# Attention with 16 heads of 16: two heads share one PSUM bank for the products with the values

**Trace summary.** How to read it: one execution, slowest core, us unless ns; L and a number is a source line. 1 busy time by engine, 2 the same in 40 slices (tenths; PEclk the granted TensorE clock), 3 DMA queues, 4 the chain that set the end, 5 groups by cost and what they waited for, 6 DMA issues and landing times.

```text
span 912.5 us, 13799 instructions
## 1 busy us (share of the span) xinstructions
PE 780.8 (86%) x4418; PEld 503.0 (55%) x4418; DVE 679.8 (75%) x1303; ACT 477.6 (52%) x828; POOL 257.4 (28%) x241
## 2 busy tenths in 40 slices
PE   5687886679999998999997999898899997999880
PEld 2555664435555555555555545684555555567670
DVE  4999999669889889998885649855888886444225
ACT  0021112228878877788783465725788883322220
POOL 0615426443555570024200446410001000000304
PEclk9799999779999999999999999999999999999995
DMA  8301101531132132111104100037511110000323
GB/s 271 112 1 46 47 1 46 182 126 46 63 106 73 61 121 101 33 39 29 35 14 139 46 1 1 20 94 257 170 58 58 53 36 1 1 1 3 126 99 98
DMA packets 50899, 64.18 MB, mean 70 GB/s; under 512 B 4320, under 2 KB 42432, under 8 KB 50592
## 3 DMA queue, kind: packets, MB, share of 16 engines
q1 hardware_dynamic: 49792, 61.44, 20.7%
q0 software_dynamic: 768, 2.10, 0.7%
q10 hardware_dynamic: 288, 0.00, 0.0%
HBM read 40.46 MB, written 19.92 MB: 66 GB/s over the span
## 4 chain that ended last, share of the span: by engine, by line
PE 57%; DVE 21%; ACT 10%; issue 7%; POOL 2%; DMA 1%; ACTq 0%; SPq 0%; POOLq 0%; DVEq 0%
PE psum L574 38%; PE psum L783 15%; ACT R L1180 5%; DVE R L248 4%; DVE R L256 4%; DVE R L1451 3%; ACT R L1065 3%; PE psum L805 2%; DVE small L1607 1%; DVE R L1677 1%; POOL R L2008 1%; DVE X L1425 1%; DVE stats L1418 1%; DVE X L1413 1%; POOL slot_in L2003 1%
## 5 line engine op out<-in xcount | busy, mean ns | idle before, releaser
L1180 ACT ACTIVATE R<-R,negm 128x1024 f32<-128x1024 f32 (+4 forms) x256 | 213.3, 852 | 27.9 <-DVE negm L1523 15.4
L783 PE MATMUL psum<-ident_s,R 128*128 128x128 f32 x1344 | 191.7, 275 | 24.8 <-ACT R L1065 13.8
L783 PEld LDWEIGHTS psum<-ident_s,R 128*128 128x128 f32 x1344 | 154.9, 141 | 72.9 <-ACT R L1180 45.9
L1065 ACT ACTIVATE R<-psum 128x512 f32<-128x512 f32 (+3 forms) x273 | 140.7, 521 | 91.5 <-PE psum L574 45.5
L1536 DVE COPY R<-psum 128x512 f32<-128x512 f32 (+1 forms) x192 | 122.8, 640 | 3.2 <-PE psum L783 2.9
L574 PE MATMUL psum<-qks 96*128 96x512 bf16 (+3 forms) x384 | 115.1, 355 | 3.4 <-DVE R L1703 1.8
L574 PE MATMUL psum<-R,vst 128*32 128x512 f32 x768 | 102.1, 604 | 0.0
L1934 POOL COPY vst<-R 128x128 f32<-128x128 f32 (+2 forms) x64 | 18.1, 285 | 294.4 <-PE psum L574 231.9
L1526 DVE CUSTOM_DVE_ANT_0 R<-psum,R 128x1024 f32<-128x1024 f32 x64 | 77.9, 1219 | 20.3 <-issue 11.9
L574 PEld LDWEIGHTS psum<-qks 96*128 96x128 bf16 x384 | 32.3, 98 | 81.5 <-DVE negm L1526 51.7
L574 PE MATMUL psum<-R,ident_s 128*128 128x256 f32 x256 | 63.3, 410 | 16.0 <-DVEq L1414 8.8
(11 more groups left out here) (285 smaller groups left out, 1281.7 us busy)
## 6 DMA issues: line engine op xcount, KB each, us to landing
qks<-q_parts SPq DMA_DIRECT2D x64, 96.0 KB
qks<-k_parts SPq DMA_DIRECT2D x32, 192.0 KB
R<-in_W SPq DMA_DIRECT2D x2, 2048.0 KB, 8.3
qks<-k_parts SPq DMA_DIRECT2D x32, 96.0 KB
q_parts<-R SPq DMA_DIRECT2D x7, 384.0 KB, 2.6
R<-in_ctxT SPq DMA_DIRECT2D x1, 2048.0 KB, 9.3
R<-in_attn_mask SPq DMA_DIRECT2D x1, 2048.0 KB, 8.8
q_parts<-R SPq DMA_DIRECT2D x7, 256.0 KB, 3.0
```

The source lines that it names most:

```text
L783: m = pe.transpose(ps[bank][:, k * P:k * P + P], prob_of(p, j)[:, (k0 + k) * P:(k0 + k) * P + P], ident[:])
L1065: return act.activation(o, i, ACT.Copy)
L1180: act.activation(prob_of(p, j)[:, 0:w], tneg[j % 4][:, 0:w], ACT.Exp, bias=negm[:, j % 4:j % 4 + 1], scale=-1.0).then_inc(sg("exped"), 1)
```

**Old kernel.**

| | us |
|---|---|
| median of 3 runs | 913.82 (910.6 to 914.27) |
| profiled execution | 914.28, span 912.5 |
| PE busy in 280 to 330 us (full passes) | 47.09 of 50 |
| PE busy in 330 to 380 us (full passes) | 46.00 of 50 |
| PE busy in 680 to 730 us (short passes) | 46.46 of 50 |
| DVE busy in the same three stretches | 44.42, 45.70, 42.69 |
| ACT busy in the same three stretches | 41.17, 39.40, 42.84 |
| granted clock of PE in the same three stretches | 1.00 |
| L1065, ACT copy of the bank (work<-psum), x64 in all, mean | 0.598 |
| L805, PE transposes back, x256 in all | 38.6 busy |
| L1544, DVE sum of the four parts, mean | 0.436 |

**Task.**

```python
# cross attention with an additive mask, layer 0 (2 batches, 512 queries, 1024 keys, 16 heads of 16)
scores = jnp.einsum('bhqd,bhkd->bhqk', qh, kh) / np.sqrt(hd)
scores = scores + attn_mask
scores = jnp.where(key_padding_mask[:, None, None, :], NEG_INF, scores)
attn = jax.nn.softmax(scores, axis=-1)
out = jnp.einsum('bhqk,bhkd->bhqd', attn, vh)
out = out.transpose(0, 2, 1, 3).reshape(B, Tq, H * hd)
...
# attention of layer 1: the same with a causal mask, 512 queries and 512 keys, 16 heads of 16
```

**Change tried.** Head s of a pair now writes only column groups 2s and 2s+1 of bank 6, and the blocks of 128 keys alternate between the two. The four matmuls of one `values` call, which had four column groups, have two. The bank is copied out, turned back and summed once per pair, after both heads. `osum` and `rden` are laid out by pairs, and the normalising multiplication at the end of a pass is four instructions in place of one.

```diff
--- before.py
+++ after.py
@@ -88,8 +88,8 @@
             return upT[:, n, D:FI] if base < 6 else (work[0], work[1], attTf)[n % 3]
 
         otT = work[0]
-        osum = sb("osum", [P, QT, H, HD + 1])
-        rden = sb("rden", [P, QT, H])
+        osum = sb("osum", [P, H // 2, 2 * QT, HD + 1])
+        rden = sb("rden", [P, H // 2, 2 * QT])
         negm = sb("negm", [P, 4])
 
         psum = ctx.enter_context(nc.psum_tensor("psum", [P, 8 * 512], F32))
@@ -189,8 +189,10 @@
                 total[k] += tiles
             for k in ("pT_act", "pT_dve", "tA", "tV"):
                 total[k] += tiles if p["full"] else tiles // 2
-            for k in ("v_staged", "pv", "oT_copied", "o_ready", "summed"):
+            for k in ("v_staged", "pv"):
                 total[k] += H
+            for k in ("oT_copied", "o_ready", "summed"):
+                total[k] += H // 2
             for k in ("qk_in0", "qk_in1") if p["full"] else ("qk_in0", "qk_in1", "qk_in2", "qk_in3"):
                 total[k] += H // 2 * 32 if p["full"] else H // 4 * 32
         block = ctx.enter_context(nc.Block())
@@ -790,17 +792,18 @@
                     since(pe, p, "pT_act", cnt_a(p, i, 4 * s + 4))
                     since(pe, p, "pT_dve", cnt_v(p, i, 4 * s + 4))
                     since(pe, p, "v_staged", 2 * i + s + 1)
-                    since(pe, p, "oT_copied", 2 * i + s)
-                    for g in range(4):
-                        k = 4 * half + g
-                        m = mm(ps[6][32 * g:32 * g + 32, :], vst[:, s, k, :], pT[s][:, k, :], half == 0, k >= p["kb"] - 4)
+                    if s == 0:
+                        since(pe, p, "oT_copied", i)
+                    for k in range(4 * half, 4 * half + 4):
+                        g = 2 * s + k % 2
+                        m = mm(ps[6][32 * g:32 * g + 32, :], vst[:, s, k, :], pT[s][:, k, :], k < 2, k >= p["kb"] - 2)
                     if 4 * half + 4 == p["kb"]:
                         m.then_inc(sg("pv"), 1)
 
-                def back(p, i, s):
-
-                    since(pe, p, "oT_copied", 2 * i + s + 1)
-                    since(pe, p, "summed", 2 * i + s)
+                def back(p, i):
+
+                    since(pe, p, "oT_copied", i + 1)
+                    since(pe, p, "summed", i)
                     for q in range(QT):
                         m = pe.transpose(ps[7][:, q * P:q * P + P], otT[:, q * P:q * P + P], ident[:])
                     m.then_inc(sg("o_ready"), 1)
@@ -821,21 +824,18 @@
                         elif p["next"]:
                             score(p["next"], 0, j + ahead - 8)
                         turn(i, j)
-                        if j == halves - 1 and q:
-                            back(q, before, 0)
                         if 2 <= j <= 1 + halves and q:
                             values(q, before, 1, j - 2)
                         if j == 3 + halves and q:
-                            back(q, before, 1)
+                            back(q, before)
                         if 6 <= j <= 5 + halves:
                             values(p, i, 0, j - 6)
                 over_pairs(pe, body, p)
                 if not p["next"]:
-                    back(p, H // 2 - 1, 0)
                     for half in range(halves):
                         values(p, H // 2 - 1, 1, half)
-                    back(p, H // 2 - 1, 1)
-                    since(pe, p, "summed", H)
+                    back(p, H // 2 - 1)
+                    since(pe, p, "summed", H // 2)
 
             attend(passes[0])
             attend(passes[1])
@@ -1191,9 +1191,9 @@
                                  ps[bank][:, 0:nk * P].rearrange("p (k q) -> p k q", k=nk))\
                                 .then_inc(sg("pT_act"), 1)
 
-                def out_oT(p, i, s):
-                    since(act, p, "pv", 2 * i + s + 1)
-                    since(act, p, "o_ready", 2 * i + s)
+                def out_oT(p, i):
+                    since(act, p, "pv", 2 * i + 2)
+                    since(act, p, "o_ready", i)
                     copy(otT[:], ps[6][:]).then_inc(sg("oT_copied"), 1)
 
                 def body(i, last):
@@ -1212,20 +1212,14 @@
                             out_pT(p, i, j - 1)
                         elif q:
                             out_pT(q, before, 7)
-                        if j == 0 and q and p["full"]:
-                            out_oT(q, before, 0)
                         if j == (4 if p["full"] else 3) and q:
-                            out_oT(q, before, 1)
-                        if j == 7 and not p["full"]:
-                            out_oT(p, i, 0)
+                            out_oT(q, before)
                 if not p["full"] and not p["prev"]:
                     exp(p, 0, 0)
                 over_pairs(act, body, p)
                 if not p["next"]:
                     out_pT(p, H // 2 - 1, 7)
-                    if p["full"]:
-                        out_oT(p, H // 2 - 1, 0)
-                    out_oT(p, H // 2 - 1, 1)
+                    out_oT(p, H // 2 - 1)
 
             attend(passes[0])
             attend(passes[1])
@@ -1537,22 +1531,24 @@
                                             ps[bank][:, 0:nk * P].rearrange("p (k q) -> p k q", k=nk))\
                                 .then_inc(sg("pT_dve"), 1)
 
-                def finish(p, i, s):
-
-                    since(dve, p, "o_ready", 2 * i + s + 1)
-                    o4 = ps[7].rearrange("p (t g d) -> p t d g", t=QT, g=4)
-                    dve.tensor_reduce(osum[:, :, bass.ds(i * 2 + s, 1), :].rearrange("p t o d -> p t (o d)"),
-                                      o4[:, :, 0:HD + 1, :], AX, ALU.add).then_inc(sg("summed"), 1)
+                def finish(p, i):
+
+                    since(dve, p, "o_ready", i + 1)
+                    o2 = ps[7].rearrange("p (a g d) -> p a d g", a=2 * QT, g=2)
+                    dve.tensor_reduce(osum[:, bass.ds(i, 1), :, :].rearrange("p o a d -> p (o a) d"),
+                                      o2[:, :, 0:HD + 1, :], AX, ALU.add).then_inc(sg("summed"), 1)
 
                 def normalise_heads(p):
 
-                    since(dve, p, "summed", H)
+                    since(dve, p, "summed", H // 2)
                     if p is passes[0]:
                         dve.wait_ge(sg("part_last"), 12)
                     link(dve.reciprocal(rden[:], osum[:, :, :, HD]))
-                    TT(att[:, p["b"] * QT:p["b"] * QT + QT, :].rearrange("p t (h d) -> p t h d", h=H),
-                       osum[:, :, :, 0:HD], rden[:].unsqueeze(3).broadcast_to([P, QT, H, HD]), ALU.mult)\
-                        .then_inc(sg("pass"), 1)
+                    for t in range(QT):
+                        m = TT(att[:, p["b"] * QT + t, :].rearrange("p (i s d) -> p i s d", i=H // 2, s=2),
+                               osum[:, :, 2 * t:2 * t + 2, 0:HD],
+                               rden[:, :, 2 * t:2 * t + 2].unsqueeze(3).broadcast_to([P, H // 2, 2, HD]), ALU.mult)
+                    m.then_inc(sg("pass"), 1)
 
                 ahead = 2 if p["full"] else 3
                 if not p["prev"]:
@@ -1571,10 +1567,8 @@
                             row_max(p, i, j + ahead)
                         elif p["next"]:
                             row_max(p["next"], 0, j + ahead - 8)
-                        if j == (2 if p["full"] else 1) and q:
-                            finish(q, before, 0)
                         if j == (6 if p["full"] else 5) and q:
-                            finish(q, before, 1)
+                            finish(q, before)
                             if first:
                                 normalise_heads(q)
                         if p is passes[1] and 1 <= i <= 3 and j in (3, 7):
@@ -1588,8 +1582,7 @@
                 over_pairs(dve, body, p, p is passes[1])
                 if not p["next"]:
                     out_pT(p, H // 2 - 1, 7)
-                    finish(p, H // 2 - 1, 0)
-                    finish(p, H // 2 - 1, 1)
+                    finish(p, H // 2 - 1)
                     normalise_heads(p)
                     dve.wait_ge(sg("pass"), passes.index(p) + 1)
```

**Estimate beforehand.** PE, busiest at 92 to 94% of full stretches and 93% of the short one, was taken as the bound, so added work mostly shows. Full passes +37 us and short passes +14 us gave about +51 us, 965 us; range 945 to 985 us.

**Effect.** New time over old: 1.0817, so slower.

The changed kernel takes 988.63 us (median of 4 runs, 985.97 to 990.53) against 913.58 us before: 75.1 us more, ratio 1.0817 with a 95% interval of 1.0793 to 1.0841. It is slower, as forecast, and by more than forecast: 965 us was predicted, and 985 us was the end of the range.

What follows compares the result with a forecast made beforehand.

Steps and rivals of the forecast that it cites:

- the size of a call and the number of calls: PE's value matmuls: two column groups need four rounds, about 0.85 us more per call, for 96 calls, 64 full and 32 short.
- PE's idle time absorbs part of it: Per head, 1.15 us counted of net 1.48 us in full passes, 0.45 of 0.63 us in short ones.
- what the pairing gives back: On PE's queue, half of the 64 turnings back go, each freeing about 0.43 us.
- The net of 0.63 us per head in the short passes: PE's added work per head there, with one values call per head every 3.57 us, before any absorption.
- the copies and sums don't count: The copy on ACT and sum on DVE that go with the turnings back are on engines with more room.
- The way to the other side: Value matmuls overlap without separate groups: call stays 1.06 us, 14 us saved, 900 us; faster by over 0.5% had chance 0.06.

**Why the prediction was right in direction and wrong in size.**

**The main cause.** A call is the four matmuls of a head's probabilities with its values for 512 keys. The change spread them over two column groups of the array in place of four (a column group is the 32 columns that one of these matmuls fills). Matmuls on different groups run side by side, those on one group one after another, so a call, which is eight instructions, takes four rounds and not two: 1.91 us against 1.06 us. Value matmuls kept PE, the matrix engine, busy for 102.1 us before and 182.2 us after. With the groups alone halved in the old kernel, and nothing paired, it took 994.98 us against 913.65 us: 81.3 us more, of 75.1 us that the whole change costs. With all four in one group the call took 3.62 us and the kernel 1155.51 us. The Trainium skill, "TensorEngine Tiling (Array Packing)", Key Properties, says that different tiles can run matmuls in parallel; these durations agree.

**Right: the size of a call and the number of calls.** The prediction had 0.85 us more for each of 96 calls, read from four instructions in flight at the start and at the end of a call. The traces have 1.91 less 1.06 us, which is 0.85 us, and 96 times that is 81.6 us. One reading was too neat: it had the second four start only when the first four are through. The second round starts 0.43 us after the first, whose records last 0.6 us, so eight are in flight for some 0.17 us; the length of a call isn't touched by that.

**Wrong: that PE's idle time absorbs part of it.** This is the step that failed. The prediction took PE's idle share over a whole stretch (6 to 8%) as room for the new work, and so counted 1.15 us per head of a net 1.48 us in the passes with 1024 keys (full) and 0.45 of 0.63 us in those with 512 keys (short): 51 us in place of 67.5 us. The idle time isn't in the steps that grew. The chain of waits of the old kernel over two steps of a full pass, the first of them with a values call (start, length, what):

```profile
345.32 0.88 PE psum L783 x8
346.20 1.53 PE psum L574 x10
347.73 0.88 PE psum L783 x8
```

It is PE from end to end: turning the probabilities (L783), then the values call and the next scores (L574). Over a step without values it is not:

```profile
350.17 0.93 ACT R L1180
351.09 0.12 issue
351.20 0.60 ACT R L1065
351.80 0.14 issue
351.94 1.06 PE psum L783 x8
```

Here PE waits for ACT, which takes the exponential (L1180) and then copies a bank out of PSUM (L1065). In the head from 339.99 to 348.54 us one such wait, of 0.48 us, is all of PE's idle time. In the steps with values PE was the limit before the change, and 0.85 us more of it is 0.85 us more of time. In the changed kernel the chain over a step with values reads

```profile
398.08 2.38 PE psum L576 x10
400.46 0.88 PE psum L785 x8
```

with 2.38 us where 1.53 us stood, all of the 0.85 us. With two groups alone the full passes grew by 48.7 us where their 60 calls inside the stretch have 51.0 us, so at most some 2 us were absorbed, and PE's waits for that copy stayed (13.5 us in 29 places before, 14.7 us in 31 with two groups alone). In the short passes, whose 30 calls have 25.5 us, they grew by 26.2 us: nothing.

**Wrong in size: what the pairing gives back.** Sharing a bank between two heads removes 32 of the 64 turnings back (four transposes on PE that bring the product back in place). The prediction credited each with its 0.43 us of PE's queue, 14 us in all. With the pairing alone, both heads adding into the same four groups, the kernel took 911.15 us against 913.65 us, about 2.5 us less (ratio 0.9968, 0.9947 to 0.9989). In the short passes PE's waits for the exponential grew from 6.7 to 13.1 us, which takes back 6.4 of the 6.5 us that the 15 turnings back gone from that stretch had occupied: they stood in front of a wait. The net of 0.63 us per head in the short passes was thus too low even without absorption: from one head's call to the next it was 3.57 us before (701.15 to 704.72 us) and is 4.41 us in the changed kernel (749.58 to 753.99 us), 0.84 us more. On top of two groups the pairing seems worth more, 994.98 less 988.63 us, or 6.4 us. The two kernels were measured at different times, and of the 7.2 us between their profiled spans (994.0 and 986.8 us) only 3.7 us lie in the two stretches of passes; 3.2 us lie before the first row maximum, where both do the same work. So what the pairing is worth on top of two groups stays open between some 3 and 6 us.

**Not contradicted: the copies and sums don't count.** ACT and DVE were busy for some 14 and 12 us less with the pairing alone too, and the 2.5 us gained there are all that could have come of it. No run took the copies and sums away by themselves.

**The sum.** Two groups +81.3 us, pairing on top of them -6.4 us, together +75 us, where the prediction had +51 us. Had it charged its own net work without absorption, 67.5 us, it would have said 981 us: 16.5 of the 24 us that it missed are the absorption. The other 7.5 us are the turnings back, which by these medians gave 6.4 us and not 14 us.

**The way to the other side** was that a call stays at 1.06 us whatever the groups, with 900 us. The 1.91 us on two groups and the 3.62 us on one rule it out.

**What to carry to other kernels.**

Before a matmul with few weight columns gives up a column group to save a copy or a transpose later, count the rounds: the groups of the array are capacity, and leaving half of them idle doubled the rounds here and took a call from 1.06 to 1.91 us. Idle time of an engine, averaged over a stretch, is not room for new work; ask whether the chain of waits passes through that engine in the step that grows, and whether what is removed stands in front of a wait that would swallow it.

**What the runs showed of the hardware.**

- The time of fp32 matmuls with 32 weight columns and 512 moving columns went by the groups at work: 1.06, 1.91 and 3.62 us for eight instructions on four, two and one. The mean of a single one stays near 0.6 us in all of them (604, 599 and 595 ns), so only the busy time (102.1, 183.5 and 347.3 us for all 768) and the starts tell.
- Putting the full-array matmuls of a score (one or two) between the halves of such a call on two groups cost some 0.27 us with no wait in the trace, and the kernel with 75 such splits took 22.8 us more. The order of matmuls with different shapes on the array was not free here even where nothing waited.
